# A graph-attention layer with a routed feed-forward layer on Trainium2: a prologue laid out anew around a second mask buffer

## The chip, the cores and the metric

One Trainium2 chip (trn2), one core of it, with its five engines: TensorE (PE), VectorE (DVE), ScalarE (ACT), GpSimd (POOL) and SyncE (SP), which here issues the DMAs. The metric is the time of one execution on the device in microseconds, the median of several.

## What is computed

Input `x` has 1354 rows of 256 values, `adj` is a 1354 x 1354 mask of zeros and ones. In float32:

```python
def gnn(inp, adj, W, a, wtrans):
    h = inp @ W
    e = leaky_relu(h @ a[:256] + (h @ a[256:]).T, 0.2)
    att = softmax(where(adj > 0, e, -1e12), axis=1)
    neg = -softmax(where(adj > 0, -e, -1e12), axis=1)
    return elu(concatenate([att @ inp, neg @ inp], 1) @ wtrans)

def ffn(x):
    flat = layernorm(x) * ln_scale + ln_bias
    shared = swiglu(flat @ shared_in.T) @ shared_out.T + shared_out_b
    # gates: one of 2 groups, then the best 2 of its 4 experts; comb holds their weights, cnt marks them
    h = swiglu(flat @ expert_in.T)
    routed = cnt @ expert_out_bias + sum(comb[:, e] * (h @ expert_out[e].T) for e in range(8))
    return shared + routed

x = x + gnn(layernorm(x), adj, W, a, wtrans)
x = x + ffn(x)
```

## The kernel before, in words

The rows are cut in 11 tiles. Every float32 product is made of float16 parts: a high part, a low part (the rest), and three products of them. What ScalarE writes as a high part is followed by a subtraction on VectorE or GpSimd for the low part. Each engine has its own program, written out by hand in the order in which it is to run; semaphores join them. An instruction that waits holds up all behind it on its engine.

*Prologue.* x is read in tiles, normalised (`norms` on VectorE, `normalise` on ScalarE, with `rs0` from GpSimd), transposed on TensorE and split in `inp_hi` and `inp_lo`. `W @ a` is folded in two columns `wa`; `st_row` multiplies them with the input to give the rows s and t (one value per node, in every partition), `st_cols` the same as columns. On VectorE `columns` makes of them `t_ramp` and three bfloat16 parts of t (`t_parts`), which TensorE transposes (L1360) to `t_rows`, and a DMA puts in three rows of the mask. `v_tile(j)` is the product of input tile j with `wtrans`, in one PSUM bank; `v_high` and `v_low` take it out. `row_sums` and `row_mean` give the mean row, which stands in for the padding.

*Weights.* 14 pieces of 512 KB pass through 6 staging buffers: 0 is `wtrans`, 1 to 4 the inner weights of both branches, 5 `sh_out`, 6 to 13 the eight experts' outer weights. Pieces 2, 3, 4, 5, 8, 10 and 12 are split by GpSimd alone (`weight_split`, three operations), the others by ScalarE (`weight_hi`) and VectorE (`weight_lo`). Piece n is fetched when piece n - 6 is split.

*Attention of tile t.* `mask(t)` turns a 124-row block of `adj` to 0 or -1e30 in `madj`. `prepare_max` takes the largest and smallest masked t (VectorE, two passes over 1354 columns), `prepare_shift` makes two columns of `mcol` from them; `mrow_part`, `mrow_copy` transpose these. `shifts(t, u)` on TensorE puts mask plus shift in PSUM, in three units u of 4, 4 and 3 tiles of neighbours; `scores` (VectorE) adds `ramp`, `exps` and `highs` (ScalarE) and `lows` (GpSimd) follow, and `attend(t, u)` multiplies with the values. `tail_start`, `tail_middle`, `tail_end` finish the row: division, elu, residual, layer norm.

*Feed-forward of tile f = t - 1* is interleaved with attention of tile t in `tile(t)`: `flat_transposes`, `gate_logits`, `hidden(f, 0)` (shared), `hidden(f, 1)` (experts), `counts`, `shared_out`, four expert pairs. On VectorE `gate_start`, `gate` and `gate_end` choose the experts, and `swiglu` and the sums follow. `counts` waits for `cnt` of `gate_end` and for `hid` of the shared branch. The first `tile(1)` has branches of its own (`first`).

The same `work` memory holds the early input tiles and later the scores. There is one `madj`, so `mask(t)` waits until the `shifts` of tile t - 1 have read it:

```python
act.wait_ge(adj_in, (t + 1) * 32)
after(act, q_ready, NU * t)
nc.scalar.activation(madj[0:R, 0:N], adj_sb[0:R, :], ACT.Sign).then_inc(madj_sign, 1)
```

## Time and profile before

| | us |
|---|---|
| median of 3 runs | 372.06 |
| lowest, highest | 370.69, 374.31 |
| profiled execution | 374.17 |
| its span, first to last instruction | 372.4 |
| TensorE busy | 330.7 (89%) |
| VectorE, ScalarE, GpSimd busy | 283.3, 208.5, 161.3 |

The rows further down come from that one profiled execution; times in it count from the start of its span. A row of a timeline has start, duration, engine, line of the kernel, operation, what it writes and reads with shapes, and how many instructions it stands for; behind, in brackets, how long the engine was idle ahead of it and who ended that. The granted clock is TensorE's: 1.00 is 2.4 GHz, 0.50 is 1.2 GHz.

### The profile page before, as it was taken

How to read it: one execution, taken by the hardware profiler on the slowest of the kernel's cores; microseconds unless marked ns; L12 is line 12 of the kernel's file. 1: busy time of each engine (PE TensorE's matmuls, PEld its weight loads, DVE VectorE, ACT ScalarE, POOL GpSimd, SP SyncE). 2: the span in 40 equal slices, each digit the busy share in tenths (PEclk: the TensorE clock that was granted, in tenths of full speed). 3: DMA queues.
4: the chain of work that ended last, by engine and by line, in shares of the span. 5: the costliest groups of instructions: out<-in, count | busy, mean ns of one | idle time of the engine just before them, and what ended most of it. 6: DMA issues, size and time to landing. Idle time of an engine off the chain costs nothing.

```text
span 372.4 us, 7677 instructions
## 1 busy us (share of the span) xinstructions
PE 330.7 (89%) x2940; PEld 232.6 (62%) x2940; DVE 283.3 (76%) x761; ACT 208.5 (56%) x395; POOL 161.3 (43%) x142
## 2 busy tenths in 40 slices
PE   1596595686879999999999999999999999999996
PEld 0362254384438749659669668578578588497563
DVE  5837975898987778878867977977877877876564
ACT  2779488457435827747638547457467368262120
POOL 7299829163514514515525335335245155052120
PEclk9999699698989999999999999999999999999999
DMA  8999400062000201202002002002002000000000
GB/s 233 294 244 264 150 0 0 2 184 75 1 2 15 72 0 27 64 2 58 29 3 87 1 15 75 1 15 74 0 15 69 0 15 2 0 17 2 0 15 13
DMA packets 10387, 19.89 MB, mean 53 GB/s; under 512 B 1970, under 2 KB 7330, under 8 KB 10351
## 3 DMA queue, kind: packets, MB, share of 16 engines
q1 hardware_dynamic: 10344, 19.40, 18.7%
q8 instruction: 23, 0.38, 0.4%
q14 instruction: 14, 0.11, 0.1%
q10 hardware_dynamic: 6, 0.01, 0.0%
HBM read 18.01 MB, written 1.39 MB: 52 GB/s over the span
## 4 chain that ended last, share of the span: by engine, by line
PE 61%; DVE 12%; issue 11%; ACT 11%; DMA 3%; POOL 1%; SPq 0%; ACTq 0%; DVEq 0%
PE psum L1286 10%; PE psum L1283 10%; PE psum L1282 10%; PE psum L1246 8%; PE psum L1210 4%; PE psum L1205 4%; PE psum L1206 4%; ACT madj L563 3%; PE psum L1193 3%; DMA stage<-ex_out 2%; ACT work L621 2%; PE psum L1263 2%; ACT gact L648 1%; ACT h_hi L654 1%; DVE work L889 1%
## 5 line engine op out<-in xcount | busy, mean ns | idle before, releaser
L513 POOL TENSOR_TENSOR work<-work 128x992 f16<-128x992 f32 (+3 forms) x33 | 64.2, 1947 | 39.1 <-ACT work L626 39.1
L1282 PE MATMUL psum<-ew,h_hi 128*128 128x512 f16 x176 | 67.1, 381 | 1.7 <-ACT h_hi L654 1.1
L1283 PE MATMUL psum<-ew,h_hi 128*128 128x512 f16 x176 | 67.2, 382 | 0.0
L522 POOL TENSOR_TENSOR h_lo<-hid,h_hi 128x496 f16<-128x496 f32 (+1 forms) x22 | 37.9, 1722 | 51.9 <-ACT h_hi L654 51.9
L1246 PE MATMUL psum<-flat_hi,in_hi 128*128 128x124 f16 (+1 forms) x352 | 57.9, 217 | 1.2 <-POOL flat_lo L517 1.2
L1246 PE MATMUL psum<-flat_hi,in_lo 128*128 128x124 f16 (+1 forms) x352 | 58.0, 217 | 0.0
L1246 PE MATMUL psum<-flat_lo,in_hi 128*128 128x124 f16 (+1 forms) x352 | 57.9, 217 | 0.0
L1206 PE MATMUL psum<-v_lo,work 128*128 128x256 f16 x242 | 55.6, 275 | 0.0
L1205 PE MATMUL psum<-v_hi,work 128*128 128x257 f16 x242 | 55.5, 275 | 0.0
L1286 PE MATMUL psum<-ew,h_lo 128*128 128x512 f16 x176 | 46.1, 385 | 0.0
L862 DVE CUSTOM_DVE_ANT_0 ttr_out<-madj,t_row 128x1354 bf16<-128x1354 bf16 x22 | 36.1, 1641 | 12.0 <-issue 12.0
L1006 DVE SCALAR_TENSOR_TENSOR acc_o<-psum,comb,acc_o 128x256 f32<-128x256 f32 x43 | 20.8, 484 | 27.8 <-PE psum L1286 27.5
L621 ACT ACTIVATE work<-work 128x992 f32<-128x992 f32 (+3 forms) x33 | 31.4, 951 | 17.6 <-DVE work L889 17.6
L889 DVE TENSOR_TENSOR work<-psum,ramp 128x496 f32<-128x496 f32 (+3 forms) x66 | 38.1, 619 | 1.1 <-POOL work L513 0.6
L641 ACT ACTIVATE flat<-psum,lnsb 128x128 f32<-128x128 f32 x22 | 8.9, 453 | 50.7 <-PE psum L1218 50.7
L616 ACT ACTIVATE ramp<-s_row,t_ramp 128x124 f32<-128x124 f32 (+1 forms) x121 | 36.1, 382 | 0.9 <-DVE t_ramp L835 0.9
L1246 PEld LDWEIGHTS psum<-flat_hi,in_hi 128*128 128x128 f16 x352 | 35.1, 100 | 1.5 <-POOL flat_lo L517 1.3
L1246 PEld LDWEIGHTS psum<-flat_lo,in_hi 128*128 128x128 f16 x352 | 34.4, 98 | 0.2
L1246 PEld LDWEIGHTS psum<-flat_hi,in_lo 128*128 128x128 f16 x352 | 34.4, 98 | 0.0
L1210 PE MATMUL psum<-v_hi,work 128*128 128x257 f16 x242 | 32.9, 277 | 0.0
L626 ACT ACTIVATE work<-work 128x992 f16<-128x992 f32 (+3 forms) x33 | 31.5, 955 | 1.0
L497 POOL TENSOR_TENSOR mv<-mv,neg_half 128x1 f32<-128x1 f32 x11 | 6.1, 551 | 58.2 <-DVE mv L919 58.2
(186 smaller groups left out, 686.5 us busy)
## 6 DMA issues: line engine op xcount, KB each, us to landing
adj_sb<-adj SPq DMA_DIRECT2D x11, 592.4 KB
stage<-ex_out SPq DMA_DIRECT2D x8, 512.0 KB, 7.4
out<-acc_o SPq DMA_DIRECT2D x11, 112.0 KB
xall<-x SPq DMA_DIRECT2D x1, 1120.0 KB
xall<-x SPq DMA_DIRECT2D x2, 512.0 KB, 4.9
stage<-sh_in SPq DMA_DIRECT2D x2, 512.0 KB, 10.4
stage<-ex_in SPq DMA_DIRECT2D x2, 512.0 KB, 11.4
adj_sb<-adj SPq DMA_DIRECT2D x10, 63.5 KB
```

The costliest lines, as they stand in the source:

```text
L513: nc.gpsimd.tensor_tensor(scored(p_lo[:, u], t, u), scored(prob[:, u % 2], t, u), scored(p_hi[:, u], t, u), ALU.subtract).then_inc(plo_don ...
L522: nc.gpsimd.tensor_tensor(h_lo[:, w, :, 0:r], by_chunk(hid, r), h_hi[:, w, :, 0:r], ALU.subtract).then_inc(hlo_done[w], 1)
L616: nc.scalar.activation(ramp[:, j, 0:r], s_row[:, i], ACT.Relu, bias=t_ramp[:, j:j + 1], scale=1.0 - SLOPE).then_inc(ramp_ready, 1)
L621: nc.scalar.activation(pr, pr, ACT.Exp).then_inc(exp_done, 1)
L889: nc.vector.tensor_tensor(o3, q3, ramp[:, j0:j0 + n, 0:rows(t)], ALU.subtract if s else ALU.add).then_inc(z_done, 1)
L1205: mm(acc_ps[s][:, 0:VW], lhsT=p_hi[:, u, s, i], rhs=v_hi[:, j0 + j, s, 0:VW], start=(j0 + j == 0), stop=False)
L1206: mm(acc_ps[s][:, 0:C], lhsT=p_hi[:, u, s, i], rhs=v_lo[:, j0 + j, s, :], start=False, stop=False)
L1210: ins = mm(acc_ps[s][:, 0:VW], lhsT=p_lo[:, u, s, j * P:(j + 1) * P], rhs=v_hi[:, j0 + j, s, 0:VW], start=False, stop=(j0 + j == T - 1))
L1246: ins = mm(bank[:, c * P:c * P + rows(t)], lhsT=a[:, w, k, cols], rhs=b[:, k, 0:rows(t)], start=(n == 0), stop=(n == len(terms) - 1))
L1282: mm(bank, lhsT=h_hi[:, 1, k, :], rhs=ew[:, 0, k, cols], start=(k == 0), stop=False)
L1283: mm(bank, lhsT=h_hi[:, 1, k, :], rhs=ew[:, 1, k, cols], start=False, stop=False)
L1286: ins = mm(bank, lhsT=h_lo[:, 1, k, :], rhs=ew[:, 0, k, cols], start=False, stop=(k == KH - 1))
```

## The change

- `madj` becomes two buffers, taken in turn; `mask(t)` waits for the `shifts` of tile t - 2. The rows of t go to both by two DMAs of SyncE in place of one of ScalarE.
- Normalisation of input tiles 8 to 10 moves from ScalarE to GpSimd. `wa_rep`, a copy of `wa_parts` along 128 columns, goes; TensorE reads the one column by a broadcast.
- On VectorE `columns` stands between the two maxima of tile 0, ahead of all `v_low`; the scores of tile 0 stand among the `v_low`, and the maxima of tile 1 behind the tail of tile 0.
- On TensorE the first part of the s row stands ahead of the value tiles, the rest ahead of `attend(0, 2)`; attention of tile 0 is spread among the value tiles. In tile 1 `mrow_part(1)` and `shifts(1, 0)` stand behind `hidden(0, 0)`, `shifts(1, 1)` behind `hidden(0, 1)`.
- On ScalarE the row sums are spread (the first one behind `t_row`), and `ramps(1)` moves into tile 1, as do some `weight_hi`. On GpSimd the splits of pieces 2, 3 and 4 stand ahead of tile 0, 5 ahead of its last `lows`, 8 behind it, 10 and 12 in tile 1 (before: 2, 3, 4, 5 and 8 ahead, 10 behind tile 0, 12 in tile 1).
- SyncE fetches `adj` for tile 1 and piece 6 first, then waits for `t_rows`, and only then fetches x by rows and the other pieces.

Its core:

```diff
-            sp.wait_ge(inp_ready, T)
+            def load_adj(t):
+                after(sp, madj_sign, t)
+                for a, b in (LAST_PARTS if t == T - 1 else ROW_PARTS):
+                    sp.dma_start(adj_sb[a:b, :], adj[t * R + a:t * R + b, :]).then_inc(adj_in, 16)
+
+            load_adj(1)
+            load_weight(STAGES)
+            sp.wait_ge(t_rows_done, 1)
+            sp.wait_ge(prep_chain, 2)
+            for m in madj:
+                sp.dma_start(m[T_PART:SHIFT, :], t_rows[:, :]).then_inc(t_rows_in, 16)
+            sp.wait_ge(inp_ready, BY_ACT_ROWS)
+            sp.wait_ge(inp_scaled, T - BY_ACT_ROWS)
...
-            for n in range(STAGES, len(weights)):
+            for n in range(STAGES + 1, len(weights)):
                 load_weight(n)
-                if n == STAGES + 1:
-                    sp.wait_ge(madj_sign, 1)
-                    for a, b in ROW_PARTS:
-                        sp.dma_start(adj_sb[a:b, :], adj[R + a:R + b, :]).then_inc(adj_in, 16)
+                if n == STAGES + 5:
+                    load_adj(2)
...
-            nc.gpsimd.memset(madj[:, :], 1.0)
+            for m in madj:
+                nc.gpsimd.memset(m[:, :], 1.0)
...
                 lows(t, 1)
+                if t == 1:
+                    weight_split(BY_POOL[5])
                 hid_low(f, 0)
                 lows(t, 2)
                 hid_low(f, 1)
-                if isinstance(t, int) and t == 1:
-                    weight_split(BY_POOL[-1])
+                if t == 1:
+                    weight_split(BY_POOL[6])
                 rstd(t)
...
-            for n in BY_POOL[:-2]:
+            for n in BY_POOL[:3]:
                 weight_split(n)
-            pool.wait_ge(sums_ready, 2 * KC)
...
             lows(0, 0)
             lows(0, 1)
+            weight_split(BY_POOL[3])
             lows(0, 2)
-            weight_split(BY_POOL[-2])
+            weight_split(BY_POOL[4])
             rstd(0)
...
+                m = madj[t % 2]
                 act.wait_ge(adj_in, (t + 1) * 32)
-                after(act, q_ready, NU * t)
-                nc.scalar.activation(madj[0:R, 0:N], adj_sb[0:R, :], ACT.Sign).then_inc(madj_sign, 1)
+                after(act, q_ready, NU * (t - 1))
+                nc.scalar.activation(m[0:R, 0:N], adj_sb[0:R, :], ACT.Sign).then_inc(madj_sign, 1)
...
             act.wait_ge(consts, 1)
             mask(0)
             weight_hi(1)
-            act.wait_ge(inp_h, T)
-            row_sums(0, 0)
-            row_sums(0, 1)
...
                 f = t - 1
                 flat_part(f)
                 first = isinstance(t, int) and t == 1
+                if first:
+                    ramps(1)
+                    mrow_copy(1)
                 exps(t, 0)
                 highs(t, 0)
                 if first:
-                    weight_hi(11)
+                    weight_hi(7)
                 exps(t, 1)
                 highs(t, 1)
                 if first:
-                    weight_hi(13)
+                    weight_hi(9)
                 route_exp(f)
                 tanhs(f, 0)
                 if more:
@@ -695,8 +701,11 @@
                 hid_high(f, 0)
                 if first:
                     cnt_copy(f)
+                    weight_hi(11)
                 exps(t, 2)
                 highs(t, 2)
+                if first:
+                    weight_hi(13)
                 tanhs(f, 1)
...
-            v_high(0)
-            act.wait_ge(inp_l, T)
-            row_sums(1, 0)
-            v_high(1)
+            row_sums(0, 0)
             act.wait_ge(s_mm, 1)
             nc.scalar.activation(s_row[:, 0:512], s_ps, ACT.Copy, scale=1.0 / (X_SCALE * W_SCALE)).then_inc(rows_done, 1)
-            row_sums(1, 1)
-            v_high(2)
-            v_high(3)
+            row_sums(0, 1)
+            v_high(0)
+            act.wait_ge(t_rows_tr, 1)
+            nc.scalar.activation(t_rows[:, :], t_rows_ps[0:3, 0:NP], ACT.Copy).then_inc(t_rows_done, 1)
+            v_high(1)
             act.wait_ge(tcols, 2)
             act.wait_ge(rows_done, 2)
             ramps(0, 0, 4)
+            v_high(2)
+            mrow_copy(0)
+            v_high(3)
+            ramps(0, 4, 8)
             v_high(4)
-            act.wait_ge(t_rows_tr, 1)
-            nc.scalar.activation(t_rows[:, :], t_rows_ps[0:3, 0:NP], ACT.Copy).then_inc(t_rows_done, 1)
-            act.wait_ge(t_rows_done, 1)
-            act.dma_start(madj[T_PART:SHIFT, :], t_rows[:, :]).then_inc(t_rows_in, 16)
+            exps(0, 0)
+            highs(0, 0)
             v_high(5)
-            ramps(0, 4, 8)
-            mrow_copy(0)
             v_high(6)
+            act.wait_ge(inp_l, T)
+            row_sums(1, 0)
+            exps(0, 1)
+            highs(0, 1)
+            v_high(7)
+            row_sums(1, 1)
             ramps(0, 8, T)
-            v_high(7)
-            exps(0, 0)
             v_high(8)
-            highs(0, 0)
+            bias_high()
+            exps(0, 2)
             v_high(9)
-            exps(0, 1)
+            highs(0, 2)
             v_high(10)
-            highs(0, 1)
-            first_tile()
+            mask(1)
+            weight_hi(6)
+            elu_part(0)
+            rest_of_s()
...
                 first = isinstance(t, int) and t == 1
+                if first:
+                    gate_start(f, logit_ps)
                 scores(t, 0)
                 if first:
                     weight_lo(6)
-                    weight_lo(7)
                 else:
                     add_pair(f - 1, 3)
                 scores(t, 1)
                 if first:
-                    weight_lo(9)
-                gate_start(f, logit_ps)
+                    weight_lo(7)
+                else:
+                    gate_start(f, logit_ps)
                 gate(f)
                 swiglu(f, 0)
+                if first:
+                    weight_lo(9)
                 scores(t, 2)
...
-            v_low(0)
-            prepare_max(1)
-            v_low(1)
+            prepare_max(0, 0)
             columns()
-            v_low(2)
+            prepare_max(0, 1)
             prepare_shift(0)
-            for j in range(3, 6):
+            for j in range(4):
...
+            scores(0, 2)
             v_low(9)
-            scores(0, 2)
             v_low(T - 1)
-            prepare_start(1)
-            prepare_max(0)
-            prepare_max(1)
-            prepare_shift(1)
-            tail_start(0)
-            tail_middle(0)
-            tail_end(0)
             dve.wait_ge(bias_done, 1)
             nc.vector.tensor_scalar(lnsb[:, :, :], lnsb[:, :, :], X_SCALE, None, ALU.mult).then_inc(ln_scaled, 1)
             low = slice(LOW, 2 * LOW)
             nc.vector.scalar_tensor_tensor(out=bias_parts[low, :], in0=bias_rows[low, :], scalar=H_SCALE * W_SCALE / CNT_SCALE, in1=bias_parts[low, :],
                                            op0=ALU.mult, op1=ALU.subtract).then_inc(bias_done, 1)
+            tail_start(0)
+            tail_middle(0)
+            tail_end(0)
+            prepare_start(1)
+            prepare_max(1, 0)
+            prepare_max(1, 1)
+            prepare_shift(1)
             tile(1, True)
             for t in range(2, T - 2):
...
                 st_cols(t - TR)
                 inp_transpose(t)
-                if t == TR + 2:
-                    st_row(t_ps[:, 0:512], 1, 0, 4)
-            st_cols(T - TR)
+            st_row(t_ps[:, 0:512], 1, 0, 4)
             st_row(t_ps[:, 512:1024], 1, 1, 8)
             st_row(t_ps[:, 1024:], 1, 2, T).then_inc(t_mm, 1)
-            for t in range(T - TR + 1, T):
...
             def tile(t, more):
                 f = t - 1
                 first = isinstance(t, int) and t == 1
-                shifts(t, 0)
-                if first:
-                    st_row(s_rest_ps[:, 0:512], 0, 1, T)
-                    st_row(s_rest_ps[:, 512:], 0, 2, T).then_inc(s_mm, 1)
+                if not first:
+                    shifts(t, 0)
                 flat_transposes(f)
                 if not first:
                     pe.wait_ge(mrow_ready, t + 1)
                     expert_pair(f - 1, 3)
-                shifts(t, 1)
+                    shifts(t, 1)
                 if first:
                     pe.wait_ge(rows_done, 3)
                     low_done(pe, 1)
                     low_done(pe, 4)
                 gate_logits(f, logit_ps)
                 hidden(f, 0)
+                if first:
+                    mrow_part(1)
+                    shifts(t, 0)
+                    hidden(f, 1)
+                    shifts(t, 1)
                 attend(t, 0)
                 shifts(t, 2)
-                hidden(f, 1)
+                if not first:
+                    hidden(f, 1)
                 counts(f)
...
                     expert_pair(f, p)
                 shared_out(f)
 
+            st_row(s_ps, 0, 0, T).then_inc(s_mm, 1)
             low_done(pe, 0)
             v_tile(0)
-            v_tile(1)
-            pe.wait_ge(rows_done, 1)
-            st_row(s_ps, 0, 0, 4).then_inc(s_mm, 1)
-            v_tile(2)
-            v_tile(3)
-            v_tile(4)
-
             pe.wait_ge(tcols, 3)
             pe.wait_ge(rows_done, 2)
             for j in range(T):
                 ins = nc.tensor.transpose(t_rows_ps[0:3, j * P:(j + 1) * P], t_parts[:, j, :], ident_b[:, :])
             ins.then_inc(t_rows_tr, 1)
+            v_tile(1)
+            v_tile(2)
+            mrow_part(0)
+            v_tile(3)
+            v_tile(4)
+            pe.wait_ge(t_rows_in, 32)
+            pe.wait_ge(vl_done, 1)
+            shifts(0, 0)
             v_tile(5)
-            mrow_part(0)
             v_tile(6)
+            shifts(0, 1)
             v_tile(7)
-
-            pe.wait_ge(t_rows_in, 16)
-            pe.wait_ge(vl_done, 5)
-            shifts(0, 0)
-            v_tile(8)
-            v_tile(9)
-            shifts(0, 1)
-            v_tile(T - 1)
-            shifts(0, 2)
-            pe.wait_ge(vl_done, 9)
             pe.wait_ge(pads, 1)
             attend(0, 0)
+            v_tile(8)
+            shifts(0, 2)
+            v_tile(9)
+            pe.wait_ge(vl_done, 8)
             attend(0, 1)
+            v_tile(T - 1)
             pe.wait_ge(vl_done, T)
+            st_row(s_rest_ps[:, 0:512], 0, 1, T)
+            st_row(s_rest_ps[:, 512:], 0, 2, T).then_inc(s_mm, 1)
             attend(0, 2)
-            mrow_part(1)
             tile(1, True)
             for t in range(2, T - 1):
                 tile(t, True)
```

What stands on VectorE in tile 1, from the first scores to the gate, before:

```order
L889 TENSOR_TENSOR work<-psum,ramp 128x4x124 [waits q_ready,ramp_ready,plo_done]
L889 TENSOR_TENSOR work<-psum,ramp 128x4x124
L772 SCALAR_TENSOR_TENSOR ew<-stage,ew 128x1024 [waits w_hi] x2
L889 TENSOR_TENSOR work<-psum,ramp 128x4x124 [waits q_ready,ramp_ready,plo_done]
L889 TENSOR_TENSOR work<-psum,ramp 128x4x124
L772 SCALAR_TENSOR_TENSOR ew<-stage,ew 128x1024 [waits w_hi]
L934 SCALAR_TENSOR_TENSOR gl<-psum,gate_bias 128x10 [waits logits]
L940 TENSOR_SCALAR pen<-gl 128x1 [waits gl_done]
L941 TENSOR_SCALAR pen<-gl 128x1
L944 TENSOR_SCALAR z<-gl,pen 128x4 [waits gate_chain]
L944 TENSOR_SCALAR z<-gl,pen 128x4
L946 TENSOR_REDUCE route<-z 128x1 [waits gate_chain]
```

and now:

```order
L945 SCALAR_TENSOR_TENSOR gl<-psum,gate_bias 128x10 [waits logits]
L900 TENSOR_TENSOR work<-psum,ramp 128x4x124 [waits q_ready,ramp_ready,plo_done]
L900 TENSOR_TENSOR work<-psum,ramp 128x4x124
L787 SCALAR_TENSOR_TENSOR ew<-stage,ew 128x1024 [waits w_hi]
L900 TENSOR_TENSOR work<-psum,ramp 128x4x124 [waits q_ready,ramp_ready,plo_done]
L900 TENSOR_TENSOR work<-psum,ramp 128x4x124
L787 SCALAR_TENSOR_TENSOR ew<-stage,ew 128x1024 [waits w_hi]
L951 TENSOR_SCALAR pen<-gl 128x1 [waits gl_done]
L952 TENSOR_SCALAR pen<-gl 128x1
L955 TENSOR_SCALAR z<-gl,pen 128x4 [waits gate_chain]
L955 TENSOR_SCALAR z<-gl,pen 128x4
L957 TENSOR_REDUCE route<-z 128x1 [waits gate_chain]
```

`gl` (the gate's logits) moved from behind the second scores to the front, the gate's own operations stand where they did, behind the second scores, and one `ew` split of three moved behind them.

On GpSimd, from tile 0's `lows` (L513 before, L522 now) to tile 1, before:

```order
L513 TENSOR_TENSOR work<-work 128x8x124 [waits phi_done] x2
L513 TENSOR_TENSOR work<-work 128x2x3x124 [waits phi_done]
L504 TENSOR_SCALAR ew<-stage 128x1024 [waits staged4]
L506 TENSOR_SCALAR stage<-stage 128x1024 [waits w_pool_chain]
L508 TENSOR_TENSOR ew<-stage,ew 128x1024 [waits w_pool_chain]
L497 TENSOR_TENSOR mv<-mv,neg_half 128x1 [waits stats1]
L517 TENSOR_TENSOR flat_lo<-flat,flat_hi 128x256 [waits flat_h]
L513 TENSOR_TENSOR work<-work 128x8x124 [waits phi_done] x2
L522 TENSOR_TENSOR h_lo<-hid,h_hi 128x4x124 [waits hhi_shared]
L513 TENSOR_TENSOR work<-work 128x2x3x124 [waits phi_done]
L522 TENSOR_TENSOR h_lo<-hid,h_hi 128x4x124 [waits hhi_expert]
```

and now, from tile 0's last `lows` on:

```order
L506 TENSOR_TENSOR mv<-mv,neg_half 128x1 [waits stats1]
L526 TENSOR_TENSOR flat_lo<-flat,flat_hi 128x256 [waits flat_h]
L522 TENSOR_TENSOR work<-work 128x8x124 [waits phi_done] x2
L513 TENSOR_SCALAR ew<-stage 128x1024 [waits staged4]
L515 TENSOR_SCALAR stage<-stage 128x1024 [waits w_pool_chain]
L517 TENSOR_TENSOR ew<-stage,ew 128x1024 [waits w_pool_chain]
L531 TENSOR_TENSOR h_lo<-hid,h_hi 128x4x124 [waits hhi_shared]
L522 TENSOR_TENSOR work<-work 128x2x3x124 [waits phi_done]
L531 TENSOR_TENSOR h_lo<-hid,h_hi 128x4x124 [waits hhi_expert]
L513 TENSOR_SCALAR ew<-stage 128x1024 [waits staged0]
L515 TENSOR_SCALAR stage<-stage 128x1024 [waits w_pool_chain]
```

The three operations of piece 10's split stood behind tile 0's `lows` (L504, L506, L508 before) and now stand between the second `lows` of tile 1 and its first `h_lo`. Behind tile 0's `lows`, ahead of the first row shown, now stands piece 8, and piece 5 between them.

## Rows read from the trace of the kernel before

**Rows 1.** waits of TensorE from 112 us on (total, times, longest); ScalarE's timeline, tile 4
```profile
PE psum L1263 <- ACT cnt_t L662: 3.6, 8, 0.5
...
199.70 1.33 ACT L563 ACTIVATE madj<-adj_sb 124x1354 bf16<-124x1354 f32 x1 [0.93 <-PE psum L1193]
```

**Rows 2.** waits of TensorE from 0 to 112 us (us in total, times, longest)
```profile
PE psum L1184 <- DVE mcol L876: 6.4, 2, 5.8
PE psum L1360 <- DVE t_parts L844: 5.0, 1, 5.0
```

**Rows 3.** timeline of VectorE, column parts of t (start, duration, operation)
```profile
35.04 1.16 DVE L835 SCALAR_TENSOR_TENSOR t_ramp<-st_col,t_pad 128x11 f32<-128x11 f32 x1
...
38.58 1.98 DVE L844 TENSOR_TENSOR t_parts<-t_rest,t_parts 128x11 bf16<-128x11 f32 x1
```

**Rows 4.** timeline of GpSimd, the splits beside them, and `lows` of tile 1
```profile
32.85 3.32 POOL L508 TENSOR_TENSOR in_lo<-stage,in_hi 128x1024 f16<-128x1024 f32 x1
...
36.15 1.04 POOL L504 TENSOR_SCALAR so_hi<-stage 128x1024 f16<-128x1024 f32 x1
...
38.40 2.12 POOL L508 TENSOR_TENSOR so_lo<-stage,so_hi 128x1024 f16<-128x1024 f32 x1
...
76.83 5.09 POOL L513 TENSOR_TENSOR work<-work 128x992 f16<-128x992 f32 x2 [0.65 <-ACT work L626]
```

**Rows 5.** timeline of TensorE, markers in tiles 0 and 1
```profile
72.55 0.38 PE L1218 MATMUL psum<-ident_f,tail_sb 128*128 128x128 f32 x2
...
76.23 0.23 PE L1246 MATMUL psum<-flat_hi,in_hi 128*128 128x124 f16 x1 [1.18 <-POOL flat_lo L517]
...
87.98 0.23 PE L1252 MATMUL psum<-ident_h,cnt 128*128 128x128 f16 x1 [3.42 <-DVE cnt L960]
...
96.98 0.38 PE L1282 MATMUL psum<-ew,h_hi 128*128 128x512 f16 x1 [1.07 <-ACT h_hi L654]
...
108.29 0.44 PE L1218 MATMUL psum<-ident_f,tail_sb 128*128 128x128 f32 x2 [1.99 <-DVE tail_sb L925]
```

**Rows 6.** timeline of VectorE, tail of tile 0, scores, weights and gate of tile 1
```profile
66.83 0.16 DVE L897 RECIPROCAL stat<-psum 128x1 f32<-128x1 f32 x1
...
71.16 0.41 DVE L925 TENSOR_SCALAR tail_sb<-tail_sb,mv 128x256 f32<-128x256 f32 x1 [0.68 <-POOL mv L497]
...
72.12 1.26 DVE L889 TENSOR_TENSOR work<-psum,ramp 128x496 f32<-128x496 f32 x2
...
78.43 3.52 DVE L944 TENSOR_SCALAR z<-gl,pen 128x4 f32<-128x4 f32 x2
```

**Rows 7.** timeline of GpSimd, the mask buffer's memset
```profile
2.57 1.27 POOL L461 MEMSET madj<- 128x1408 bf16 x1
```

**Rows 8.** timeline of TensorE, first and last of a value tile's six matmuls
```profile
51.33 0.38 PE L1176 MATMUL psum<-wt_hi,inp_hi 128*128 128x512 f16 x1
...
52.41 0.38 PE L1176 MATMUL psum<-wt_hi,inp_lo 128*128 128x512 f16 x1
```

**Rows 9.** busy time by stretch (length, each engine, granted clock, DMA share, GB/s)
```profile
47.90:61.10 13.20, 12.56 (x96) 9.09 (x94) 7.21 (x13) 11.48 (x16) 7.27 (x5) 1.00 0.00 0
...
67.00:72.40 5.40, 4.92 (x18) 2.25 (x19) 4.18 (x15) 2.91 (x5) 0.57 (x1) 0.54 0.01 3
```

**Rows 10.** ScalarE's groups from 0 to 112 us (busy, mean ns | idle before), and one of VectorE
```profile
L616 ACT ACTIVATE ramp<-s_row,t_ramp 128x124 f32<-128x124 f32 x33 | 10.0, 383 | 0.9 <-DVE t_ramp L835 0.9
...
L608 ACT ACTIVATE v_hi<-psum 128x512 f16<-128x512 f32 x11 | 6.4, 591 | 1.5 <-PE psum L1176 1.4
...
L621 ACT ACTIVATE work<-work 128x992 f32<-128x992 f32 x5 | 5.1, 1024 | 2.0 <-DVE work L889 2.0
...
L595 ACT ACTIVATE work<-inp_lo 128x1408 f16<-128x1408 f16 x2 | 2.8, 1384 | 0.0
...
L772 DVE SCALAR_TENSOR_TENSOR in_lo<-stage,in_hi 128x1024 f16<-128x1024 f32 x1 | 1.2, 1226 | 2.1 <-ACT in_hi L570 2.1
```

**Rows 11.** DMA issues of the outer experts' weights (KB each, median us to landing)
```profile
stage<-ex_out SPq DMA_DIRECT2D x8, 512.0 KB, 7.4
```

106 lines of the change are left out of this document (50 added, 56 removed).

## The prediction

> **What bounds the kernel now.** I read the waits of TensorE first, by stretch. From tile 2 on it waits for one thing only, in eight places, 3.6 us in all: `cnt_t` from ScalarE [rows 1]. ScalarE is late there because `mask` stood 0.93 us idle for the `shifts` matmuls that still read the single `madj` [rows 1]. So tiles 2 to 9 run at TensorE's pace but for 0.46 us each, and whatever else is to be won lies ahead of 112 us. There the two longest waits for VectorE are 5.0 us for `t_parts` and 5.8 of 6.4 us for `mcol` of tile 1 [rows 2]. Then the timelines of VectorE and GpSimd, side by side, say why `t_parts` is late: of four chained operations on 11 columns the first takes 1.16 and the last 1.98 us, and they end at 40.56 [rows 3], and the first and the last end just where a GpSimd operation of a weight split ends (32.85 + 3.32 = 36.17; 38.40 + 2.12 = 40.52) [rows 4]. The chain for the rest of the stretch is read from markers: first transposes of tile 0's output (`flat_transposes`) at 72.55, `hidden` at 76.23, `counts` at 87.98 after a 3.42 us wait for `cnt`, first expert pair at 96.98, the same transposes for tile 1 at 108.29 [rows 5]. 
>
> **The change, by parts.** All times are those of the profiled execution, which took 374.17 us with a span of 372.4; the median shown is 372.06, so a sum on the first is lowered by 2.1 at the end.
>
> *Second mask buffer.* `mask(t+1)` asks for `shifts` of tile t-1, long done. It can start 0.93 us earlier, more than the 0.46 us stall: 8 x 0.46 = 3.6 us gone [rows 1]. Nothing of the same size stands behind it in those tiles, as the list has no other wait. The second memset costs 1.3 us [rows 7] ahead of GpSimd's first `rs0`, and moves the normalisation by as much. It is covered: the row means leave ScalarE's queue ahead of `t_row`, and `max` 0 then stands behind the weight splits, not behind `t_row`. If that cover fails it costs 1.3. `wa_rep`'s four copies go from beside GpSimd's `rs0`, worth 0; the broadcast operand is loaded beside 512-column matmuls, 0, at most a few tenths either way. Three normalisations go to GpSimd ahead of a DMA for which it waits anyway: 0.
>
> *Columns between the maxima.* GpSimd now does three splits before tile 0, and the third ended at 36.17 [rows 4]. It starts at the same DMA and meets the same number of VectorE operations, so it still ends at 36. The four column operations begin earlier, but find splits all the way; the last can pass when the third split is done. So `t_parts` is there at 36.2 instead of 40.56: 4.3 us earlier. At worst they come as late as before (0), at best no split is in their way (-8). I take -4.3.
>
> *Tile 0 among the value tiles.* From 36.3: 11 transposes 1.3 us, four value tiles at 1.3 us each (six matmuls, 51.33 to 52.41 and one more spacing) [rows 8], and 1.7 us for the low clock that the trace shows after a wait of this length (granted 0.54 from 67.0 to 72.4, after 5.8 us idle) [rows 9]. The first `shifts` come at 44.7, not 47.9. From there to the end of attention TensorE had 12.56 us of work [rows 9]; now three more value tiles (3.9) and the rest of the s row (2.3) lie in between: 63.5 us if it never waits. But ScalarE's queue from value tile 1 to value tile 10 holds 10 evacuations of 0.59, 11 ramps (10.0 us for 33), two row sums of 1.38 and a read, and six exp and copy operations of 1.0, two of them shorter [rows 10]: 18 us, 17 with overlaps, and it starts at 40.5 and waits some 4 us for scores and for the mean. That puts the last `v_low` at 62.4. The s row and `attend(0, 2)` stand behind it: 66.7 to 68.4, by the clock. Before, attention ended at 61.1. Between 63.5 and 68.4 I take 66.0, as not every wait of ScalarE need add up. The tail took 4.7 us (66.83 to 71.57) [rows 6] and no longer waits for the second tile's maxima, so `flat_transposes(0)` comes at 70.8 against 72.55. The 5.8 us stall is filled, and most of it is spent on work that was hidden in it before.
>
> *Tile 1 on TensorE.* Before, `shifts(1, 0)` ran while tile 0's tail was worked on, so that scores(1, 0) came at 72.12 [rows 6], and the s row kept the clock up: `hidden(0, 0)` ran at full speed. Now TensorE is idle for some 4.7 us, then does `hidden(0, 0)` at 70.8 + 3.7 = 74.5 (the same distance as before [rows 5]). Its 48 matmuls take 2.6 us at the high clock and 5.2 at the low; I take 4.6, as the clock was low for 5.4 us after the last such gap [rows 9]. Then `mrow_part(1)`, its copy and `shifts(1, 0)`: 1.6 us. scores(1, 0) start at 80.7, 8.6 us later than before. This is the term that turns the sum.
>
> *Tile 1 on VectorE.* scores 1.26, exp and copy 2.0, `lows(1, 0)` 2.1, and `weight_lo(7)`, which is blocked by these lows, 1.2 [rows 4, 6, 10]: the gate starts at 87.4. Now `lows(1, 1)` (2.1) and the split of weight 10 (like the one from 36.15 to 40.52, 4.4 [rows 4]) stand directly behind each other on GpSimd, while the gate has six operations with two SBUF operands or the blockable form in a chain. They get in at the ends of those four: the gate ends at 94.1. swiglu 1.3, `weight_lo(9)` 1.2 and scores(1, 2) 1.0 follow, `cnt` 0.35: `counts(0)` at 97.9 instead of 87.98, +9.9. TensorE idles for some 10 us of it. The split costs 4.4 of this; if VectorE slips in earlier, 0; if every operation of the gate has to wait for one of GpSimd's, 6.
>
> The Trainium skill, in "SBUF — State Buffer", section "SBUF: two separate sides", says that VectorE and GpSimd share a port pair as an exclusive lock for a whole instruction, that a VectorE operation with two SBUF inputs takes it, and that whoever comes second blocks fully. This trace agrees with it in the 1.98 and the 3.52 us above. By that rule the gate ends with the split's last operation, as in the sum; without it the sum would be 4.4 us less.
>
> *From `counts` to the first expert pair.* Before 9.0 us (87.98 to 96.98 [rows 5]), for two `weight_lo`, a maximum, swiglu and the copy. Now ScalarE has `weight_hi(11)`, exp, copy and `weight_hi(13)` behind `cnt_copy` (3.5), then `weight_lo(13)`, maximum, swiglu and copy: 8.9. 0. From there to `flat_transposes(1)`, 11.3 us, the same work and the same split of weight 12: 0, -3 to +2. Weights 7 to 13 are fetched later, behind the wait for `t_rows`; weight 13 is asked for at about 87.4, and ScalarE is at it at about 100; these fetches took 7.4 us to land [rows 11]: 0.
>
> **Sum.** +9.9 - 3.6 = +6.3 on 374.17 = 380.5; on the median, 378.4. I say 378, 1.6% slower.
>
> **Rivals.**
> A, faster: the stalls go as the new order suggests. TensorE never waits in tile 0 (end 63.5, transposes 68.3), `flat_lo` isn't held up and the clock stays high (`hidden` 70.8 to 73.4, scores(1, 0) at 75), the gate runs free in 2 us from 80, `counts` at 85.9, -2.1. With -3.6: -5.7, 366 on the median. For it: 5.0 and 5.8 us of wait are really there. Against it: ScalarE's 17 us of queue, and the low clock after the 5.8 us gap.
> B, about the same: one of the two large costs is absent. Forecast without the split's block: +6.3 - 4.4 = +1.9, 374. Rival A with it: -5.7 + 4.4 = -1.3, 371.
> C, slower still: the column parts come no earlier, since the operations of GpSimd and VectorE meet in another order; the 4.3 us are lost all along the chain: 383. It is also the case in which the change does not do what its name says.
>
> **Chances.** Forecast 0.45, A 0.20, B 0.25, C 0.10. About 1% is what a measurement of this kernel can tell from no change: faster by more than that 0.22 (A, and a little of B), within it 0.24 (most of B, the lower edge of the forecast), slower 0.54 (the rest). The forecast's own range is 374 to 386 (tile 0's end 65 to 68.4, gate 0 to +2, low clock 0 to +1, second half of tile 1 -3 to +2). To hold 8 in 10 the range reaches to A: 364 to 386.
>
> **What would show it.** Right: tiles 2 to 9 at 26.3 us each instead of 26.75 with no wait for `cnt_t`; `t_parts` at about 36; last `v_low` of tile 0 at 61 to 62.5; TensorE's granted clock low in `hidden(0, 0)`; scores(1, 0) near 81; gate operations of 1 to 2 us each beside the split of weight 10; a wait of about 10 us before `counts(0)`. Wrong: if `counts(0)` comes before 92 the forecast falls, and the first place to look is the gate beside GpSimd; if attention of tile 0 ends before 65, ScalarE's queue was not its bound.

## The result, and the profile after

| | before | after |
|---|---|---|
| median of 6 runs, us | 372.52 | 378.62 |
| lowest, highest | 370.69, 375.78 | 377.08, 379.86 |
| span of the profiled execution | 372.4 | 376.2 |

The ratio is 1.0165, with a 95% interval of 1.0129 to 1.0201: the changed kernel is 6.1 us slower, where 378 us and 1.6% slower were forecast. Its profiled execution took 377.92 us.

The five longest waits of TensorE in the whole changed kernel (us in total, times, longest) answer to [rows 1, 2]:

```profile
PE psum L1149 <- ACT work L587: 10.9, 3, 9.4
PE psum L1268 <- DVE cnt L971: 10.3, 1, 10.3
PE psum L1234 <- DVE tail_sb L936: 6.8, 2, 4.8
PE psum L1374 <- DVE t_parts L855: 4.6, 1, 4.6
PE psum L1166 <- DVE v_lo L1080: 3.2, 1, 3.2
```

The waits for `cnt_t` and `mcol` are gone. New are 10.3 us for `cnt` ahead of `counts(0)` (3.4 before), 4.8 us for tile 0's output, and 3.2 us for the last `v_low` of tile 0. The same markers on TensorE's timeline as in [rows 5]:

```profile
70.30 0.69 PE L1234 MATMUL psum<-ident_f,tail_sb 128*128 128x128 f32 x2 [4.83 <-DVE tail_sb L936]
...
73.93 0.28 PE L1262 MATMUL psum<-flat_hi,in_hi 128*128 128x124 f16 x1 [0.90 <-POOL flat_lo L526]
```

`counts(0)` stands at 97.83 (before 87.98) and `flat_transposes(1)` at 118.71 (before 108.29). VectorE between scores(1,0) and `cnt`, which answers to [rows 6]:

```profile
80.51 1.25 DVE L900 TENSOR_TENSOR work<-psum,ramp 128x496 f32<-128x496 f32 x2 [5.83 <-PE psum L1209]
...
84.87 2.26 DVE L787 SCALAR_TENSOR_TENSOR ew<-stage,ew 128x1024 f16<-128x1024 f32 x1
...
87.42 2.69 DVE L955 TENSOR_SCALAR z<-gl,pen 128x4 f32<-128x4 f32 x2
90.14 0.16 DVE L957 TENSOR_REDUCE route<-z 128x1 f32<-128x8 f32 x1
90.22 1.06 DVE L961 TENSOR_TENSOR cmp_gt<-z 128x64 f32<-128x64 f32 x1
91.20 0.21 DVE L962 TENSOR_TENSOR cmp_eq<-z 128x64 f32<-128x64 f32 x1
91.45 2.04 DVE L963 TENSOR_TENSOR cmp_eq<-cmp_eq,earlier 128x64 f32<-128x64 f32 x1
...
97.60 0.17 DVE L971 TENSOR_SCALAR cnt<-picked 128x16 f16<-128x16 f32 x1
```

and GpSimd beside it, which answers to [rows 4]:

```profile
83.97 2.08 POOL L522 TENSOR_TENSOR work<-work 128x992 f16<-128x992 f32 x1 [10.10 <-ACT work L636]
87.00 2.07 POOL L522 TENSOR_TENSOR work<-work 128x992 f16<-128x992 f32 x1 [0.94 <-ACT work L636]
89.03 1.05 POOL L513 TENSOR_SCALAR ew<-stage 128x1024 f16<-128x1024 f32 x1
90.17 1.04 POOL L515 TENSOR_SCALAR stage<-stage 128x1024 f32<-128x1024 f32 x1
91.29 2.12 POOL L517 TENSOR_TENSOR ew<-stage,ew 128x1024 f16<-128x1024 f32 x1
```

Read the ends against each other. `weight_lo(7)` (84.87) ended at 87.13, 1.1 us behind the end of `lows` of unit 0 (86.05), and 1.2 us is what it takes alone. 87.42 + 2.69 = 90.11 is the end of the split's first operation (90.08), 90.22 + 1.06 = 91.28 that of the second (91.21), 91.45 + 2.04 = 93.49 that of the third (93.41).

In the two profiled spans the difference of 3.8 us is -2.25 up to `flat_transposes(0)`, +12.1 from there to `counts(0)` (15.43 became 27.53), +0.6 to `flat_transposes(1)`, and -6.6 behind it (264.1 became 257.5). The medians differ by 6.1, since the profiled execution of before was 1.7 us above its median and that of after 0.7 below; the last section says where the 1.7 stood. The -2.25 is that of one execution of each kernel: e2, e3 and e7 below have the order of the changed kernel up to this point (e7 but for a memset), and there `flat_transposes(0)` started at 71.93, 71.17 and 71.97 instead of 70.30. So a difference of up to 1.7 us in this column between two kernels is not yet the effect of an edit.

### The profile page after: what moved, and what is told of

The parts are those of the page before. It is cut to its first block, busy times and chain, and to the rows that moved or that the text cites. A ratio compares the mean times of both kernels' runs of the same rounds, so it can differ in the third digit from the quotient of the medians.

```text
span 376.2 us, 7676 instructions
## 1 busy us (share of the span) xinstructions
PE 330.7 (88%) x2940; PEld 236.0 (63%) x2940; DVE 290.4 (77%) x757; ACT 206.9 (55%) x392; POOL 159.8 (42%) x148
## 4 chain that ended last, share of the span: by engine, by line
PE 75%; DVE 12%; ACT 5%; issue 4%; POOL 3%; DVEq 0%; POOLq 0%; ACTq 0%
PE psum L1262 15%; PE psum L1298 9%; PE psum L1299 9%; PE psum L1302 9%; PE psum L1226 6%; PE psum L1222 6%; PE psum L1221 6%; PE psum L1209 3%; PE psum L1166 2%; DVE work L900 1%; PE psum L1192 1%; ACT work L631 1%; PE psum L1280 1%; PE psum L1283 1%; PE psum L1279 1%
## 5 line engine op out<-in xcount | busy, mean ns | idle before, releaser
L522 POOL TENSOR_TENSOR work<-work 128x992 f16<-128x992 f32 (+3 forms) x33 | 69.9, 2119 | 60.5 <-ACT work L636 60.5
L1298 PE MATMUL psum<-ew,h_hi 128*128 128x512 f16 x176 | 66.7, 379 | 1.1 <-issue 0.7
L1299 PE MATMUL psum<-ew,h_hi 128*128 128x512 f16 x176 | 66.7, 379 | 0.0
L1262 PE MATMUL psum<-flat_hi,in_hi 128*128 128x124 f16 (+1 forms) x352 | 60.2, 221 | 0.9 <-POOL flat_lo L526 0.9
L1262 PE MATMUL psum<-flat_hi,in_lo 128*128 128x124 f16 (+1 forms) x352 | 60.3, 221 | 0.0
L1262 PE MATMUL psum<-flat_lo,in_hi 128*128 128x124 f16 (+1 forms) x352 | 60.2, 221 | 0.0
L531 POOL TENSOR_TENSOR h_lo<-hid,h_hi 128x496 f16<-128x496 f32 (+1 forms) x22 | 30.7, 1396 | 37.8 <-ACT h_hi L664 37.8
L1302 PE MATMUL psum<-ew,h_lo 128*128 128x512 f16 x176 | 45.2, 379 | 0.0
L873 DVE CUSTOM_DVE_ANT_0 ttr_out<-madj,t_row 128x1354 bf16<-128x1354 bf16 x22 | 43.2, 1963 | 0.0
L1262 PEld LDWEIGHTS psum<-flat_hi,in_hi 128*128 128x128 f16 x352 | 36.0, 102 | 1.2 <-POOL flat_lo L526 1.0
L1262 PEld LDWEIGHTS psum<-flat_hi,in_lo 128*128 128x128 f16 x352 | 35.3, 100 | 0.0
L506 POOL TENSOR_TENSOR mv<-mv,neg_half 128x1 f32<-128x1 f32 x11 | 6.1, 553 | 57.2 <-DVE mv L930 57.2
```

The source lines that it names most:

```text
L522: nc.gpsimd.tensor_tensor(scored(p_lo[:, u], t, u), scored(prob[:, u % 2], t, u), scored(p_hi[:, u], t, u), ALU.subtract).then_inc(plo_don ...
L873: prep.link(nc.vector.tensor_tensor_reduce(out=ttr_out[:, :], in0=madj[t % 2][:, 0:N], in1=t_row[:, 0:N], scale=1.0, scalar=-2 * BIG, op0= ...
L1262: ins = mm(bank[:, c * P:c * P + rows(t)], lhsT=a[:, w, k, cols], rhs=b[:, k, 0:rows(t)], start=(n == 0), stop=(n == len(terms) - 1))
L1298: mm(bank, lhsT=h_hi[:, 1, k, :], rhs=ew[:, 0, k, cols], start=(k == 0), stop=False)
L1299: mm(bank, lhsT=h_hi[:, 1, k, :], rhs=ew[:, 1, k, cols], start=False, stop=False)
L1302: ins = mm(bank, lhsT=h_lo[:, 1, k, :], rhs=ew[:, 0, k, cols], start=False, stop=(k == KH - 1))
```

## The experiments

Twelve kernels were run. Each line is one of them: TensorE's markers in its profiled execution, and the ratio to the kernel before. "flat(0)" is the start of `flat_transposes(0)`, then come the distances to `counts(0)`, to `flat_transposes(1)` and to the end of the span.

```
kernel                  flat(0)  counts  flat(1)  end     ratio    95% interval
before                    72.55   15.43   20.31   264.1
after                     70.30   27.53   20.88   257.5   1.0165   1.0129 1.0201
e1_two_masks              75.00   15.07   20.31   257.5   0.9894   0.9850 0.9938
e2_split10_early          71.93   24.70   20.88   259.2   1.0117   1.0082 1.0153
e3_gate_early             71.17   24.05   20.87   257.5   1.0070   1.0040 1.0100
e4_s_row_behind           70.64   26.79   20.89   259.2   1.0156   1.0123 1.0190
e5_tile1_ahead            72.90   18.44   20.88   259.2   0.9995   0.9970 1.0019
e6_tile1_splits           74.36   15.60   20.82   259.1   0.9933   0.9904 0.9961
e7_memset_later           71.97   27.51   20.88   257.4   1.0159   1.0123 1.0194
e8_all                    74.00   15.60   20.82   259.2   0.9921   0.9893 0.9948
e9_two_masks_memset       73.41   14.94   20.31   257.5   0.9885   0.9860 0.9910
e10_two_masks_columns     72.54   14.67   20.31   257.6   0.9881   0.9848 0.9913
e11_two_masks_early       70.08   14.78   20.29   259.2   0.9840   0.9792 0.9889
e12_two_masks_all         70.00   14.79   20.28   257.5   0.9864   0.9827 0.9901
```

**One part alone: the second buffer (e1).** The kernel before, with this:

```diff
-        madj = sb("madj", [P, NP], BF16)
+        madj = [sb(f"madj{n}", [P, NP], BF16) for n in range(2)]
...
-                after(act, q_ready, NU * t)
+                m = madj[t % 2]
+                after(act, q_ready, NU * (t - 1))
```

> The kernel before with nothing but the second mask buffer (two madj taken in turn, both memset by GpSimd, t_rows sent to both by two DMAs of ScalarE). Theory (the sum of the prediction): the eight waits of TensorE for cnt_t, 3.6 us in all, are gone from tiles 2 to 9 and nothing of that size comes in their place; the second memset costs 0 as it is covered: 368.9 us against 372.5, ratio 0.990. Rival 1: the memset of 1.27 us moves the whole prologue: 370.2, ratio 0.994. Rival 2: the waits come back at another semaphore of the same tiles, so that the gain of the changed kernel's steady tiles is due to something else: 372.5.

Measured 369.5 us, ratio 0.9894. TensorE's waits from 105 us on are down to one line:

```profile
PE psum L1222 <- DVE tail_sb L929: 1.2, 1, 1.2
```

The theory holds, but two of its sizes don't. The distance between two `flat_transposes` is 26.14 us where it was 26.75 (as in the changed kernel), so the buffer gives 8 x 0.61 = 4.9 us, not 3.6. And the memset was on the path here (rival 1): GpSimd's fourth `rs0` came at 15.04 instead of 13.69, the first value tile at 27.97 instead of 25.99. e9 below does not tell what that cost in the time.

**The gate beside the split (e2, e3).** Both start from the changed kernel. e2 moves the split of weight 10:

```diff
                 flat_low(f)
+                if t == 1:
+                    weight_split(BY_POOL[5])
                 lows(t, 0)
                 lows(t, 1)
-                if t == 1:
-                    weight_split(BY_POOL[5])
```

> The changed kernel, with the split of weight 10 on GpSimd moved from behind lows(1,1) to ahead of lows(1,0), where GpSimd was idle from 73.9 to 84.0 us. Theory (the split's block is worth what the prediction charged, 4.4 us): the gate's operations on 4 and 64 columns are blocked only by lows(1,1), the gate ends at about 90 instead of 94.0, counts(0) comes at about 93.5 instead of 97.8, and the time is 374.3 against 378.6, ratio 0.988. Rival 1: the gate only moves its wait, since tanh and swiglu of the shared branch stand behind ScalarE's queue: the gate ends earlier but counts(0) gains 2 us or less, ratio 0.995 or above. Rival 2: weight 10 has not landed by then, and GpSimd holds up lows(1,0): slower than the changed kernel.

e3 moves the gate instead:

```diff
                 if first:
                     gate_start(f, logit_ps)
+                    gate(f)
...
                 else:
                     gate_start(f, logit_ps)
-                gate(f)
+                    gate(f)
```

> The changed kernel, with VectorE's gate operations of tile 0 moved directly behind gate_start, where VectorE was idle from 74.7 to 80.5 us and GpSimd from 73.9 to 84.0 us (swiglu and what follows keep their place behind weight_lo(7)). Theory: the gate takes about 2 us there, without a block; in tile 1 only exp, tanh and swiglu of the shared branch are left, they come at about 88.5 to 90, weight_lo(9) and scores(1,2) stand ahead of cnt, and the split of weight 10 blocks weight_lo(9) alone: counts(0) at 93 to 94 instead of 97.8, time 374 to 375 against 378.6, ratio 0.989. Rival: what decides counts(0) is ScalarE's queue and the late scores(1,0), not the gate: counts(0) stays at 96 or later, ratio 0.996 or above.

In e2 the way from `flat_transposes(0)` to `counts(0)` got 2.8 us shorter; in the time it can't be told. The median is 378.38 (ratio 1.0117), with nine of twelve executions between 377.4 and 378.8 us and three between 373.4 and 374.1, and its interval overlaps that of the changed kernel. By the median rival 1 is nearest. VectorE's timeline there:

```profile
89.04 1.81 DVE L955 TENSOR_SCALAR z<-gl,pen 128x4 f32<-128x4 f32 x2
...
91.34 0.23 DVE L963 TENSOR_TENSOR cmp_eq<-cmp_eq,earlier 128x64 f32<-128x64 f32 x1
...
95.45 0.91 DVE L969 TENSOR_SCALAR picked<-picked 128x8 f32<-128x8 f32 x1
```

The operation that took 2.04 us takes 0.23. But `lows` still block `z`, and the next block, 0.91 us at L969, stands where there was none. That one ends (96.36) with GpSimd's first `h_lo` (95.21 + 1.13 = 96.34). So the split's block is real and worth 2.8 us of the way, not the 4.4 that the sum charged. In e3 the way got 3.5 us shorter and the median 3.1 (375.56, ratio 1.0070, the intervals apart). Its gate cost nothing in VectorE's idle time, and the split of weight 10 took another victim, `cnt` itself:

```profile
93.04 2.12 DVE L971 TENSOR_SCALAR cnt<-picked 128x16 f16<-128x16 f32 x1
```

Neither is the 10.3 us wait as a whole: 7.5 us of it were left in e2 and 6.9 in e3.

**The low clock (e4).** The changed kernel, with the rest of the s row behind `attend(0, 2)`:

```diff
-            st_row(s_rest_ps[:, 0:512], 0, 1, T)
-            st_row(s_rest_ps[:, 512:], 0, 2, T).then_inc(s_mm, 1)
             attend(0, 2)
+            st_row(s_rest_ps[:, 0:512], 0, 1, T)
+            st_row(s_rest_ps[:, 512:], 0, 2, T).then_inc(s_mm, 1)
```

> The changed kernel, with the rest of the s row (12 matmuls of 512 and 384 columns, 2.3 us on TensorE) behind attend(0,2) instead of ahead of it, as it also stood behind the attention in the kernel before. Theory: attention of tile 0 ends 2.3 us earlier (63.0 instead of 65.3) and TensorE's idle stretch before flat_transposes(0) is filled by 2.3 us, so the granted clock in hidden(0,0) is no lower than 0.68 to 0.81: everything behind comes 2.3 to 3.5 us earlier, 375 to 376 against 378.6, ratio 0.991 to 0.994. If the clock alone is the cost, hidden(0,0) takes 2.6 us instead of about 5. Rival: ramps(1) and the copy of the s row on ScalarE then come late and take the place of the wait, or the idle stretch just moves to behind the tail: ratio 0.998 or above.

Measured 379.01 (378.1 to 379.7, the changed kernel 377.1 to 379.9), ratio 1.0156: no gain, so the theory fell. TensorE waits 3.22 us for the last `v_low`, then `attend(0, 2)` took 3.36 us (61.45 to 64.81), where it took 1.96 in the changed kernel (63.33 to 65.29), and there the s row stood first. Here are stretches of the changed kernel and then of e4 (length, busy TensorE, granted clock, DMA share, GB/s):

```profile
58.00:66.00 8.00, 4.42 (x30) 1.00 0.53 150
66.00:74.00 8.00, 1.75 (x7) 0.72 0.01 2
74.00:80.00 6.00, 5.52 (x52) 0.51 0.00 0
```

```profile
58.00:66.00 8.00, 4.78 (x26) 0.79 0.52 150
66.00:74.00 8.00, 2.68 (x14) 0.82 0.01 2
74.00:80.00 6.00, 5.25 (x58) 0.67 0.00 0
```

The low level (0.50 is 1.2 GHz) came in e4 right behind the wait, and took 1.4 of the 2.3 us. The edit did not bring it: the s row behind the same wait of 3.22 us took 2.28 us in the profiled executions of the changed kernel, e5 and e8, and 3.67, 3.68 and 3.76 in those of e2, e3 and e7, which have it in the same place. Here is the first of its matmuls in the changed kernel, then in e2, where the clock from 61 to 64 us was 0.50:

```profile
61.05 0.39 PE L1166 MATMUL psum<-inp_hi,wa_parts 128*128 128x512 f16 x1 [3.22 <-DVE v_lo L1080]
```

```profile
61.29 0.61 PE L1166 MATMUL psum<-inp_hi,wa_parts 128*128 128x512 f16 x1 [3.22 <-DVE v_lo L1080]
```

Against e2, e3 and e7 the attention ended 1.4 to 2.2 us earlier in e4, against the changed kernel 0.5. The tail lost 0.8 of that as its third operation met a split (1.00 us instead of 0.16), and `flat_transposes(0)` came at 70.64, within what the others show. `hidden(0, 0)` took 4.3 us instead of 4.9 (granted clock 0.58 instead of 0.50). So where the clock is low behind a wait, whatever runs next pays for it, the s row in e2 and the attention in e4, and this move of work shows no gain in the time.

**Tile 1 back ahead (e5), splits spread anew (e6).** The changed kernel, with the maxima of tile 1 ahead of the tail and TensorE's order as before:

```diff
+            prepare_start(1)
+            prepare_max(1, 0)
+            prepare_max(1, 1)
+            prepare_shift(1)
             tail_start(0)
...
             attend(0, 2)
+            mrow_part(1)
             tile(1, True)
...
-                if not first:
-                    shifts(t, 0)
+                shifts(t, 0)
                 flat_transposes(f)
```

> The changed kernel, with the preparation of tile 1 back ahead of the tail of tile 0: VectorE takes the maxima of tile 1 in its idle time before tail_start(0), TensorE transposes mrow and runs shifts(1,0) before flat_transposes(0), shifts(1,1) before gate_logits, hidden(0,1) behind attend(1,0) as in the kernel before; ScalarE's first half of mask(1) goes into its idle time before exps(0,2), ramps(1) and mrow_copy(1) around elu_part(0). The split of weight 10 stays in the gate. Theory (the late scores(1,0) is the term that turns the sum, 8.6 us of it): the tail starts at about 66 as in the changed kernel, scores(1,0) at about 71 instead of 80.5, and from the tail to flat_transposes(1) it takes 41 to 45 us as in the kernel before, not 53: 367 to 371 against 378.6, ratio to the kernel before 0.985 to 0.995. Rival 1: the gate beside the split of weight 10 is what costs, wherever tile 1 begins: counts(0) only 3 to 5 us earlier, 374, ratio 1.004. Rival 2: the maxima delay the tail by 3 us and eat a part: 373.

```diff
+            weight_split(BY_POOL[3])
             lows(0, 0)
             lows(0, 1)
-            weight_split(BY_POOL[3])
+            weight_split(BY_POOL[4])
             lows(0, 2)
-            weight_split(BY_POOL[4])
+            weight_split(BY_POOL[5])
```

> As the kernel with tile 1 prepared ahead (e5_tile1_ahead), and the splits on GpSimd spread anew: weight 5 ahead of lows(0,0), where GpSimd was idle for 11.7 us, weight 8 behind lows(0,1), weight 10 behind lows(0,2), none between the lows of tile 1. Theory (a split beside VectorE's chain of small operations costs what the prediction charged): 3 to 4.4 us less than e5_tile1_ahead, since the gate is blocked by the lows alone. Rival: the blocks only change their victim (maxima of tile 1, tail_start, rstd(0) behind the split of weight 10): within 1 us of e5_tile1_ahead.

e5: 372.8 us, ratio 0.9995. scores(1,0) came at 73.3 instead of 80.5, and 27.5 us to `counts(0)` became 18.4. That is 5.8 of the 6.1 us, the largest term of all, and still short of the 8 to 12 that were expected, since rival 2 holds as well (`flat_transposes(0)` at 72.90, the median 372.8 where the rival said 373). The maxima of tile 1 meet a split and push the tail from 65.5 to 68.1:

```profile
60.90 2.26 DVE L879 CUSTOM_DVE_ANT_0 ttr_out<-madj,t_row 128x1354 bf16<-128x1354 bf16 x1
...
63.21 2.27 DVE L879 CUSTOM_DVE_ANT_0 ttr_out<-madj,t_row 128x1354 bf16<-128x1354 bf16 x1
...
65.52 1.95 DVE L887 TENSOR_TENSOR stat<-stat,st_col 128x1 f32<-128x1 f32 x1
```

e6 adds 1.9 us (370.88): the way to `counts(0)` is 2.8 us shorter, but the split of weight 5, taken to GpSimd's idle time, now stands beside `prepare_shift(0)`, three of whose operations took 0.87, 1.02 and 2.18 us instead of 0.15 to 0.22, so that `mrow_part(0)` waited 0.84 us for `mcol` and came at 41.37 instead of 39.93 (0.4 us of that is low clock in the value tiles ahead of it), and all behind it 1.4 us later. Theory and rival each had half.

**The memset (e7, e9) and all of it (e8).** The second buffer's memset, moved:

```diff
             for a, b in NORM_PARTS:
+                if b == T:
+                    link(nc.gpsimd.memset(madj[1][:, :], 1.0))
                 pool.wait_ge(stats0, b)
```

> The changed kernel, with the memset of the second mask buffer (1.2 us) moved behind GpSimd's third rs0, where it was idle for 3.4 us. In the kernel before with two masks every step from rs0 on was 1.3 to 2 us later than in the kernel before. Theory 1 (the memset is not covered, the prediction's zero was wrong): t_row, t_parts and everything behind come 1.3 us earlier, 377.3 against 378.6, ratio 1.013. Theory 2 (covered, as the prediction had it): t_parts still ends with the third weight split at about 35.9, no change, 1.0165.

> The changed kernel with all three: tile 1 prepared ahead, splits spread anew, second memset later. If the parts add up: 2 to 4 us below e6_tile1_splits' neighbour without them, about 364 to 367, ratio to the kernel before 0.977 to 0.985, below the kernel before with two masks (0.989). Rival: the parts share the same slack and it ends with e5_tile1_ahead at 368 to 370.

> The kernel before with two mask buffers, and the memset of the second one moved behind GpSimd's third rs0, where it was idle for 3.4 us. Theory 1: there the memset stood on the path (the first v_tile at 27.97 us against 25.99 in the kernel before, t_parts at 42.36 against 40.56), and everything comes 1.3 to 1.9 us earlier: 367.7 us, ratio 0.986. Theory 2 (the changed kernel showed this: everything was 1.3 us earlier up to the maximum, and TensorE's low clock behind its wait for t_parts gave the gain back): the ratio stays at 0.989.

e7: ratio 1.0159, no gain; e9 0.9885 against 0.9894, none that can be told. In e7 the first maximum started at 26.91, and in the changed kernel and e2 to e6, with the memset in its old place, between 27.47 and 28.78. `t_parts` did not follow: it ended at 34.85 in e7, and at 35.05 in e2 and in e3, each time just behind the third weight split (34.81 in all three). The last column operation and the end of the third split, in e2 and then in e7:

```profile
34.87 0.18 DVE L855 TENSOR_TENSOR t_parts<-t_rest,t_parts 128x11 bf16<-128x11 f32 x1
...
32.67 2.14 POOL L517 TENSOR_TENSOR in_lo<-stage,in_hi 128x1024 f16<-128x1024 f32 x1
```

```profile
32.87 1.98 DVE L858 TENSOR_TENSOR t_parts<-t_rest,t_parts 128x11 bf16<-128x11 f32 x1
...
32.69 2.12 POOL L520 TENSOR_TENSOR in_lo<-stage,in_hi 128x1024 f16<-128x1024 f32 x1
```

So theory 2 holds: the memset moves the first maximum, and the third split, which it does not move, covers that. (The profiled execution of the changed kernel is itself the late one, with split and `t_parts` at 35.58 and 35.94, so e7 must not be read against it alone.) e8, with all three, came to 369.89, 0.9921. That is no better than the second buffer alone (e1): everything else in the change, mended as far as this goes, shows no gain. Of the 9.1 us between the changed kernel and e1, e5 took back 5.8, e6 another 1.9, and e8 a last 1.0, which is less than the intervals can tell.

**From the other side (e10, e11, e12).** The kernel with two buffers, with the columns behind the first maximum (e10), or with `mask(1)` and a split taken to where their engines were idle (e11), or with both and the later memset (e12). e10 and e11 in short:

```diff
             prepare_max(0, 0)
+            columns()
             v_low(0)
             prepare_max(0, 1)
             v_low(1)
-            columns()
```

```diff
             v_high(4)
+            mask(1)
             act.wait_ge(t_rows_tr, 1)
...
+            pool.wait_ge(mcol_ready, 1)
+            weight_split(BY_POOL[-2])
             lows(0, 0)
```

> The kernel before with two mask buffers, and of the rest of the change only the place of the column parts: VectorE does columns() behind the first maximum of tile 0, ahead of v_low(0) and the second maximum, and TensorE transposes t_parts ahead of v_tile(4). The splits of five weights on GpSimd stay ahead of tile 0, so a split runs beside the columns. Theory (GpSimd's operations set the pace of the column parts): t_parts ends where a split's operation ends, at about 38 to 40.2 instead of 42.4, the transposes come 2 to 4 us earlier, and the end 0 to 2 us earlier, as the second maximum and v_low(1) come later by as much and TensorE still waits 5.8 us for mcol of tile 1: ratio 0.984 to 0.989. Rival: the columns cost the same wait at another place, and ScalarE's DMA behind the second maximum holds up v_high(4): ratio 0.992 or above.

> The kernel before with two mask buffers, the second buffer used in tile 1 too: ScalarE does mask(1) in its idle time ahead of t_rows, 19 us earlier than before (with one buffer it could not, as the shifts of tile 0 still had to read it), and GpSimd splits weight 10 behind prepare_shift(0), ahead of lows(0,0), where it was idle for 9.5 us, and no longer beside the maxima of tile 1. Theory: the maxima of tile 1 start at 58 to 59.7 instead of 61.9 and the column behind them is not blocked, mcol of tile 1 is there at about 63 instead of 68.8, the tail starts at about 63 instead of 68.7, and the wait of 5.8 us for mcol is down to 1 or less: 363 to 365 us, ratio 0.976. Rival 1: TensorE's low clock behind the gap, and other waits (flat, h_hi, cnt), take half of it: 366, ratio 0.982. Rival 2: weight 10 has not landed, and its split holds up lows(0,0): slower than with two buffers alone.

> The kernel before with two mask buffers and all three edits of this call: second memset later, columns behind the first maximum, mask(1) and the split of weight 10 early. If the parts add: 1 to 3 us below the kernel with mask(1) and the split early, 361 to 363, ratio 0.971. Rival: what comes earlier on TensorE is given back to its low clock and to ScalarE's queue: within 0.3% of it.

e10: 367.64, 0.9881. `t_parts` ended at 39.98 instead of 42.36, as the theory had it, the attention ended 1.8 us earlier, and the time did not change by what can be told. e11: 366.43, 0.984, the fastest; the wait for `mcol` of tile 1 fell from 5.8 to 1.5 us, and the tail started at 65.29 instead of 68.70. Beside that the maxima stood next to `lows`, where they took 3.30 and 2.83 us, and `hidden(0, 0)` fell to the low clock (4.9 us, where e1 took 4.2 and e9 2.6). Rival 1 is nearest. e12: 366.73, within the interval of e11, as its rival had it: `t_parts` ended 5.3 us earlier than in e11 (37.21, not 42.51), but TensorE then waited 2.5 us for `mcol`, which stands behind the second maximum, and 2.2 us for scores of tile 0 (0.9 in e11), and the last `v_low` ended only 0.1 us earlier (58.24, not 58.34). Against e1 alone, e11's interval overlaps; that it beats both kernels at hand, before and after, is clear.

## Why the prediction came out

**The side and the size** were right by this sum: +9.9 in the first two tiles (measured +10.4 in the two profiled executions), of it 0 behind `counts(0)` (measured +0.6), and -3.6 behind them (measured -4.9 without the low clock of the last section). By the medians the first two tiles cost 6.1 + 4.9 = 11.0 us. The mechanism is the one named: scores(1,0) was put at 80.7 and came at 80.51, the gate's end at 94.1 and came at 94.0, `counts(0)` at 97.9 and came at 97.83, after a wait of 10.3 us. e5 shows that the late tile 1 is what turns the sum. That 378.4 and 378.6 agree to 0.2 us is luck: the errors below go both ways, and single executions of the changed kernel lie 2.8 us apart.

**Steps that missed.**
- *Second mask buffer, "8 x 0.46 = 3.6 us".* The term was mis-sized: the tile got 0.61 us shorter, not 0.46. Two rows of the kernel before account for the rest, the last matmuls ahead of the wait and the first behind it:

```profile
203.85 1.04 PE L1210 MATMUL psum<-v_hi,work 128*128 128x257 f16 x8
...
205.35 0.27 PE L1263 MATMUL psum<-so_hi,h_hi 128*128 128x256 f16 x1 [0.46 <-ACT cnt_t L662]
```

  One of these matmuls is shown 0.27 us long, and the eight start (1.04 - 0.27) / 7 = 0.11 us apart. The wait of 0.46 counts from the end of the last, but without it the next would have started 0.11 us behind that one's start, at 204.73 and not 205.35: 0.62. So the idle time listed is here a lower bound on what goes with it. The forecast for a tile, 26.3 us, was 26.14.
- *"One with an operand in PSUM does not", and two SBUF operands as the mark of what blocks.* Half of it. In the changed kernel the long ones among the column parts were two with a single operand, both CASTs of 128x11:

```profile
31.58 0.66 DVE L846 SCALAR_TENSOR_TENSOR t_ramp<-st_col,t_pad 128x11 f32<-128x11 f32 x1
...
32.43 0.95 DVE L852 CAST t_parts<-t_rest 128x11 bf16<-128x11 f32 x1
33.42 0.17 DVE L853 TENSOR_TENSOR t_rest<-t_rest,t_parts 128x11 f32<-128x11 f32 x1
33.62 2.10 DVE L854 CAST t_parts<-t_rest 128x11 bf16<-128x11 f32 x1
35.76 0.18 DVE L855 TENSOR_TENSOR t_parts<-t_rest,t_parts 128x11 bf16<-128x11 f32 x1
```

  The time came out (36.2 forecast, 35.94 measured) since the last of them still ended with the third split, 33.44 + 2.14 = 35.58.
- *The split's block, 4.4 us.* Mis-sized: e2 shows 2.8, as `lows` and `hid_low` block part of the same chain without it. Rival B, which took off the same 4.4, was priced 1.6 too far down.
- *Tile 0.* `shifts(0, 0)` were put at 44.7 (the terms named add to 44.5) and came at 43.34: the value tiles lost 0.8 us to the low clock (the first four spacings of twelve matmuls 0.39 to 0.43 instead of 0.22 us), not 1.7. In e2, e3 and e4, with the same order, they lost 1.7 to 1.9, so the term was right for those and not for this execution. The last `v_low` ended at 61.0 (62.4), attention at 65.3 (66.0), `flat_transposes(0)` stood at 70.3 (70.8).
- *The memset, "covered".* The zero was right, and one step of its reason was not: `max` 0 did stand behind `t_row` (26.99 + 1.30 = 28.29, the maximum at 28.47) and came later by the memset. The cover is the third split, which the paragraph on the columns had, as e7 shows.
- *Clock.* "Low in `hidden(0, 0)`" was right, 0.50. That it could be had back by filling the gap was not in the sum, and e4 shows no gain from it. That it would also fall on the s row or the attention of tile 0, in some executions and not in others, was named only as the upper edge of a range ("66.7 to 68.4, by the clock").

**The rivals.** A is out: TensorE did wait for ScalarE's queue (3.2 us), and the low clock came. C is out, as the column parts came 4.6 us earlier. B was the nearest, and e2 and e3 show 2.8 and 3.5 us of the way where it took off 4.4.

## What to carry to other kernels

Test the parts of a change that bundles several: one part of this one, the second buffer, was worth 3 to 5 us, and the reordering around it cost 9 to 11. Work that stands in another engine's wait is free only there; when the preparation of the next tile was moved out of it, the same work stood alone on the path. And look at several executions of the same stretch before a difference of a microsecond or two in it is put down to an edit. Before a chain of small VectorE operations is placed, look at what GpSimd does beside it; and a split that is moved away needs a place where VectorE has nothing of its own.

## What the runs showed of the hardware

- Beside GpSimd's work, small VectorE operations from SBUF to SBUF took 0.9 to 2.1 us instead of 0.17 to 0.23, with one operand as with two (CAST 128x11 2.10, TENSOR_SCALAR 128x16 2.12, TENSOR_TENSOR 128x1 1.95). Two TENSOR_SCALAR of one column (`pen`) were not held up: in the changed kernel they took 0.20 us each at 87.06 and 87.18, beside `lows` from 87.00 to 89.07. The Trainium skill, in "SBUF — State Buffer", section "SBUF: two separate sides", counts among the operations that take the shared port pair those in a two-port mode besides those with two SBUF inputs. The blocked CASTs fit that, but no row here names the mode.
- TensorE's clock behind the same wait differs from one execution to the next: behind 3.22 us of idle time the s row ran at a granted clock of 1.00 in the changed kernel, e5 and e8 (2.28 us), and mostly at 0.50 in e2, e3 and e7 (3.67 to 3.76 us). Behind the 4.83 us wait for tile 0's output `hidden(0, 0)` ran at 0.50 (4.94 us) in all four of the changed kernel, e2, e3 and e7.
- In 7 of the 14 profiled executions tile 2 took 1.7 us more than in the others (27.88 us instead of 26.20, in the kernel before 28.49 instead of the 26.8 of its neighbours). In the kernel before, whose tile 2 starts at 108.29, the granted clock was 0.90 from 106.29 to 110.29 and 0.67 to 114.29; in the changed kernel, whose tile 2 starts at 118.71, it was 1.00 from 116.71 to 124.71. In all seven of the longer ones it was 0.67 to 0.91 in these two stretches around the start of tile 2, and in the other seven 1.00. It shows in kernels of either order, so it is part of what separates one execution of a kernel from the next. What decides it is open.
